# A transformer layer on eight cores: opening loads, residual products and stack loads in another order

## What was changed

- The opening slices of x and of the query and key weights are issued only when the slice two places before them has landed.
- The stacks of heads 8 to 15 are loaded head by head, with one semaphore for the even and one for the odd head of a pair, and two weight loads move from ahead of the attention loop into it.
- The spread of the last two groups of reciprocals is a product of split parts (high and low stacked on 8 partitions) in place of one float32 product.
- The last pair's copy out of PSUM is shared by ScalarE and VectorE, its row sums are stored first, and the two first weight mixes change place.
- The residual products of the third and fourth tile alternate with the last products of the output projection.

```diff
                 for k in range(KT):
+                    if k >= 2:
+                        sp.wait_ge(xo_ld[k - 2], 16)
+                        sp.wait_ge(wq_ld[k - 2], 16)
                     sp.dma_start(raw[0][:, k, :], io["xt"][0, :, k, :]).then_inc(xo_ld[k], 16)
                     if k == 0:
                         for half, loaded in zip(HALVES, (wq_ld[0], wq_half_ld)):
...
                         continue
                     sp.dma_start(raw[1][:, k, :], io["wqkv"][0, :, k, :]).then_inc(wq_ld[k], 16)
                 for k in range(KT):
+                    for done in ((wq_ld[2],), (wq_ld[3],), (wk_ld[0],), (wk_ld[1],))[k]:
+                        sp.wait_ge(done, 16)
                     sp.dma_start(raw[2][:, k, :], io["wqkv"][1, :, k, :]).then_inc(wk_ld[k], 16)
...
-                def load_pair(pair, row):
-
-                    slot, h4 = pair // 2 % 2, 2 * (pair % 2)
-                    heads = slice(2 * pair * DH, 2 * (pair + 1) * DH)
+                def load_head(h, row):
+
+                    rows = slice(row * DH, (row + 1) * DH)
                     for stacks, dram, part in ((qs, q_dram, (0, 0, 1)[row]), (ks, k_dram, (0, 1, 0)[row])):
-                        sp.dma_start(words(stacks[slot][row * DH:(row + 1) * DH, h4:h4 + 2, :]),
-                                     dram[part, heads, :].rearrange("(h r) n -> r h n", r=DH)
-                                     ).then_inc(qk_ld[pair % PAIRS], 16)
+                        sp.dma_start(words(stacks[h // 4 % 2][rows, h % 4, :]), dram[part, h * DH:(h + 1) * DH, :]
+                                     ).then_inc(head_ld[h % 2][h // 2 % PAIRS], 16)
...
+                    if pair == PAIRED - 1:
+                        sp.wait_ge(last_out, 1)
+                        for one in range(2):
+                            sp.dma_start(sum_cols[1][(row0 + one) * DH:(row0 + one + 1) * DH, :],
+                                         o_out[1][one * ODD_HEAD + DH:one * ODD_HEAD + VW, :]).then_inc(last_sums, 16)
                     for one in range(2):
                         dst = slice((row0 + one) * DH, (row0 + one + 1) * DH)
                         first = one * ODD_HEAD
-                        sp.dma_start(sum_cols[kt % 2][dst, :],
-                                     o_out[pair % 2][first + DH:first + VW, :]).then_inc(o_st[pair % 4], 16)
+                        if pair < PAIRED - 1:
+                            sp.dma_start(sum_cols[kt % 2][dst, :],
+                                         o_out[pair % 2][first + DH:first + VW, :]).then_inc(o_st[pair % 4], 16)
                         sp.dma_start(o_half[kt % 2][dst, :],
                                      o_out[pair % 2][first:first + DH, :]).then_inc(o_st[pair % 4], 16)
 
                 def load_inverse(kt):
 
-                    sp.wait_ge(inverse_done, kt + 1)
+                    sp.wait_ge(inverse_done, kt + 1 if kt < 2 else 3 * (kt - 1) + 2)
                     if kt >= 2:
                         sp.wait_ge(rows_full, AT[("inverse", kt - 2, 0)] + 1)
-                    sp.dma_start(sums[kt % 2], sum_cols[kt % 2]).then_inc(inverse_ld[kt % 2], 16)
+                    if kt < 2:
+                        sp.dma_start(sums[kt % 2], sum_cols[kt % 2]).then_inc(inverse_ld[kt % 2], 16)
+                        return
+                    for part in range(2):
+                        sp.dma_start(words(sums_parts[kt % 2][part * KT:(part + 1) * KT, :]),
+                                     words(inverse_part[kt % 2][part][:, :])).then_inc(inverse_ld[kt % 2], 16)
...
-                sp.wait_ge(bf_done, BUTTERFLY)
-                sp.dma_start(wd_raw[3], io["wd"][3]).then_inc(wd_ld[3], 16)
-                sp.wait_ge(consts_done, 1)
-                sp.dma_start(wo_raw, io["wout"]).then_inc(wo_ld, 16)
...
-                        for row in range(3):
-                            load_pair(pair + PAIRS, row)
+                        for one in range(2):
+                            for row in range(3):
+                                load_head(2 * (pair + PAIRS) + one, row)
+                    if g == 2 * PER_PAIR + 3:
+                        sp.wait_ge(bf_done, BUTTERFLY)
+                        sp.dma_start(wd_raw[3], io["wd"][3]).then_inc(wd_ld[3], 16)
+                    if g == 3 * PER_PAIR + 3:
+                        sp.wait_ge(consts_done, 1)
+                        sp.dma_start(wo_raw, io["wout"]).then_inc(wo_ld, 16)
...
+                low_wug(0)
                 for r in rots_at(0):
                     low_rot(r)
-                low_wug(0)
...
-                pair_out(PAIRED - 1)
+                act.wait_ge(pv_done, NT)
+                act.wait_ge(o_st[1], 128)
+                nc.scalar.copy(o_out[1][0:VW, :], psum[0:VW, OUT_BANKS[1] * BANK:OUT_BANKS[1] * BANK + QN]).then_inc(o_read, 1)
...
                 high_wug(0)
-                high_wug(1)
...
+                high_wug(1)
                 load_table(ACT.Silu)
...
                 def inverse(kt):
-                    for pair in (2 * kt, 2 * kt + 1):
-                        dve.wait_ge(o_st[pair % 4], 64 * (pair // 4 + 1))
+                    dve.wait_ge(o_st[2 * kt % 4], 64 * (kt // 2 + 1))
+                    if kt < KT - 1:
+                        dve.wait_ge(o_st[(2 * kt + 1) % 4], 64 * (kt // 2 + 1))
+                    else:
+                        dve.wait_ge(last_sums, 32)
                     nc.vector.reciprocal(sum_cols[kt % 2], sum_cols[kt % 2]).then_inc(inverse_done, 1)
+                    if kt >= 2:
+                        dve.wait_ge(inverse_done, 3 * (kt - 2) + 3)
+                        nc.vector.tensor_copy(inverse_part[kt % 2][0][:, :], sum_cols[kt % 2]).then_inc(inverse_done, 1)
+                        dve.wait_ge(inverse_done, 3 * (kt - 2) + 4)
+                        nc.vector.tensor_tensor(inverse_part[kt % 2][1][:, :], sum_cols[kt % 2],
+                                                words(inverse_part[kt % 2][0][:, :]),
+                                                ALU.subtract).then_inc(inverse_done, 1)
...
-                row_item(AT[("inverse", 2, 0)])
-                o_low(2)
...
+                row_item(AT[("inverse", 2, 0)])
+                dve.wait_ge(pv_done, NT - LAG)
+                mix(0)
+                dve.wait_ge(pv_done, NT)
+                dve.wait_ge(o_st[1], 128)
+                odd = slice(ODD_HEAD, ODD_HEAD + VW)
+                nc.vector.tensor_copy(o_out[1][odd, :], psum[odd, OUT_BANKS[1] * BANK:OUT_BANKS[1] * BANK + QN]
+                                      ).then_inc(last_out, 1)
+                o_low(2)
...
-                residual_low(0)
                 inverse(3)
-                for t in range(1, TT):
+                for t in range(TT):
                     residual_low(t)
-                dve.wait_ge(pv_done, NT)
-                mix(0)
                 n = AT[("inverse", 3, 0)]
                 dve.wait_ge(rows_full, n + 1)
...
-                mix(1)
...
                 inverse_std(TT - 1)
+                mix(1)
...
                     elif kind == "inverse":
-                        pe.wait_ge(inverse_ld[h % 2], 16 * (h // 2 + 1))
-                        mm = nc.tensor.matmul(out, select[:, :], sums[h % 2], start=True, stop=True)
+                        if h < 2:
+                            pe.wait_ge(inverse_ld[h], 16)
+                            mm = nc.tensor.matmul(out, select[0:KT, :], sums[h], start=True, stop=True)
+                        else:
+                            pe.wait_ge(inverse_ld[h % 2], 48)
+                            mm = nc.tensor.matmul(out, select_r[:, :], sums_parts[h % 2], start=True, stop=True)
                     else:
-                        if r == 0 and h % 2 == 0:
-                            pe.wait_ge(qk_ld[h // 2 % PAIRS], 144 + 96 * (h // (2 * PAIRS)))
+                        if r == 0 and h >= 2 * PAIRS:
+                            pe.wait_ge(head_ld[h % 2][h // 2 % PAIRS], 96)
+                        elif r == 0 and h % 2 == 0:
+                            pe.wait_ge(qk_ld[h // 2], 144)
...
-                for half in range(2):
-                    tiles = range(half * TT // 2, (half + 1) * TT // 2)
-                    for t in tiles:
-                        pe.wait_ge(res_done, t + 1)
-                        for part in range(2):
-                            nc.tensor.matmul(bank(t), eye_r[:, :], x_res[part][:, t, :], start=False, stop=False)
-                    pe.wait_ge(o_split, 2 + half)
-                    for t in tiles:
-                        product(t, KT - 1).then_inc(y_full, 1)
+                def residual(t):
+                    pe.wait_ge(res_done, t + 1)
+                    for part in range(2):
+                        nc.tensor.matmul(bank(t), eye_r[:, :], x_res[part][:, t, :], start=False, stop=False)
+
+                residual(0)
+                residual(1)
+                for t in range(TT):
+                    if t >= 2:
```

(28 more changed lines are left out.)

## What the kernel has to compute

```python
qkv = (x @ w_qkv).reshape(b, s, 3, 16, 32)          # x: 4 x 1024 x 512
q, k, v = qkv[:, :, 0] / sqrt(32), qkv[:, :, 1], qkv[:, :, 2]
attn = softmax(where(causal_mask, q @ k.T, -1e10))  # for each of 16 heads
x = layernorm(x + (attn @ v) @ w_out)
z = fwht(x * SU_ug) / 64                            # Walsh-Hadamard transform over 512
g = silu(z @ W_gate.T * scale_gate) * (z @ W_up.T * scale_up)      # 2048 wide
y = (fwht(g * SU_dp) / 64) @ W_down.T * scale_down
out = layernorm(x + y)
```

## The kernel as it stood

| what | before |
|---|---|
| time, median of 3 runs | 333.58 us (329.94 to 374.09) |
| the profiled execution's own time | 329.61 us |
| its span, slowest core | 326.9 us |
| TensorE busy | 311.9 us, 96% |
| VectorE busy | 178.1 us, 55% |
| ScalarE busy | 141.1 us, 43% |
| GpSimd busy | 177.9 us, 54% |
| HBM read, written | 26.80 MB, 5.24 MB |

### Its profile

The page is one execution under the profiler, slowest core; times in us unless marked ns, Lnnn a source line. Parts: engine busy times, 40 slices in busy tenths (PEclk is TensorE's granted clock), DMA queues, the critical chain, the costliest instruction groups (busy, mean ns, idle before and its releaser), DMA issues.

```text
span 326.5 us, 4326 instructions; the slowest of 8 cores (322.3 to 326.9 us)
## 1 busy us (share of the span) xinstructions
PE 311.9 (96%) x1581; PEld 230.5 (71%) x1581; DVE 178.1 (55%) x368; ACT 141.1 (43%) x209; POOL 177.9 (54%) x89
## 2 busy tenths in 40 slices
PE   4899999999999999999997999999999999999993
PEld 1688888876565555555665888888888888888882
DVE  0743616788666656662297777465564552322265
ACT  2235621215545545578648564545435444122210
POOL 4616299939999999991045075674665750000000
PEclk9699999999999999999999999999999999999998
DMA  5969999998735670132321042321311000000002
GB/s 66 294 168 210 397 216 222 263 276 295 199 87 113 133 157 18 26 123 83 97 66 65 23 164 73 112 83 64 128 67 64 0 2 0 0 2 1 1 32 96
DMA packets 14829, 36.63 MB, mean 112 GB/s; under 512 B 3844, under 2 KB 4696, under 8 KB 13784
## 3 DMA queue, kind: packets, MB, share of 16 engines
q1 hardware_dynamic: 14808, 36.36, 40.3%
HBM read 26.80 MB, written 5.24 MB: 98 GB/s over the span
## 4 chain that ended last, share of the span: by engine, by line
PE 86%; DVE 7%; DMA 3%; ACT 1%; SPq 1%; issue 1%; DVEq 0%
PE psum L1168 27%; PE psum L1075 11%; PE psum L1193 11%; PE psum L1004 8%; PE psum L971 7%; PE psum L1033 7%; PE psum L1057 6%; PE psum L1030 3%; DMA raw<-in_wqkv 2%; PE psum L1155 2%; PE psum L1061 1%; PE psum L1138 1%; DVE x_own_res_lo L849 1%; PE psum L995 1%; DVE stats L884 1%; DVE wug_mixed L845 1%
## 5 line engine op out<-in xcount | busy, mean ns | idle before, releaser
L1168 PE MATMUL psum<-xt,wug_part 128*128 128x512 f32 x384 | 90.1, 390 | 0.0
L1168 PEld LDWEIGHTS psum<-xt,wug_part 128*128 128x128 f32 x384 | 72.1, 188 | 15.6
L555 POOL TENSOR_TENSOR wug_part<-wug_mixed,wug_part 128x1024 fp32r<-128x1024 f32 x16 | 39.2, 2455 | 45.0 <-ACT wug_part L627 45.0
L634 ACT ACTIVATE probs<-psum 128x1024 f32<-128x1024 f32 (+1 forms) x40 | 37.6, 940 | 34.8 <-PE psum L1061 34.6
L797 DVE CUSTOM_DVE_ANT_0 masked_rows<-psum,row_mask 128x256 f32<-128x256 f32 (+1 forms) x64 | 34.2, 557 | 17.5 <-PE psum L1004 16.3
L1193 PE MATMUL psum<-wd_hi,h_part 128*128 128x512 f32 (+1 forms) x136 | 39.9, 376 | 0.0
L1075 PE MATMUL psum<-probs,v_all 128*33 128x512 f32 (+7 forms) x256 | 38.4, 413 | 0.0
L1004 PE MATMUL psum<-k_stacks,q_stacks 96*128 96x512 f32 (+1 forms) x96 | 36.9, 413 | 0.1
L845 DVE TENSOR_TENSOR wug_mixed<-wug_raw 128x512 f32<-128x512 f32 x32 | 30.6, 999 | 0.3 <-POOL wug_part L555 0.3
L910 DVE SCALAR_TENSOR_TENSOR hidden<-psum,ws_ug,silu 128x512 f32<-128x512 f32 x16 | 12.0, 752 | 34.3 <-PE psum L1168 32.8
L561 POOL TENSOR_TENSOR rot_part<-wd_raw,rot_part 128x512 fp32r<-128x512 f32 x16 | 21.1, 1320 | 15.2 <-ACT rot_part L656 15.2
(11 more groups left out here) (112 smaller groups left out, 423.6 us busy)
## 6 DMA issues: line engine op xcount, KB each, us to landing
wug_raw<-in_wug SPq DMA_DIRECT2D x16, 512.0 KB, 3.4
wd_raw<-in_wd SPq DMA_DIRECT2D x4, 1024.0 KB, 10.9
q_stacks<-q_parts SPq DMA_DIRECT2D x24, 128.0 KB, 3.8
k_stacks<-stage_k SPq DMA_DIRECT2D x24, 128.0 KB, 3.8
k_stacks<-k_parts SPq DMA_DIRECT2D x12, 256.0 KB, 5.0
q_parts<-stage_q SPq DMA_DIRECT2D x4, 512.0 KB, 11.0
k_parts<-stage_k SPq DMA_DIRECT2D x2, 1024.0 KB, 8.4
raw<-in_wqkv SPq DMA_DIRECT2D x7, 256.0 KB, 7.5
```

What stands on the lines that cost most here:

```text
L555: nc.gpsimd.tensor_tensor(wug[f % 3][1], mixed_of(f), words(wug[f % 3][0]), ALU.subtract).then_inc(wug_done, 1)
L634: nc.scalar.activation(probs[g % NP][:, 0:n], bank(2 * (g % 2), n), ACT.Exp, scale=SCALE).then_inc(exp_done, 1)
L1168: mm = nc.tensor.matmul(bank(banks[f % 2]), wug[f % 3][wp][:, which, k, :], xt[xp][:, k, :], start=n == 0 and x == 0, stop=n == KT - 1 and ...
```

## Timing with the edit

Slower: a run takes 3.0% more time than it did.

The changed kernel takes 340.67 us (median of 4 runs, 339.53 to 343.34), 1.0305 times the kernel before (95% interval 1.0258 to 1.0352). It is slower by 3%. Every ratio here is formed from executions in which neither die (cores 0 to 3, 4 to 7) ran slower as a whole and the time lay within 1.5% of that kernel's fastest, which leaves few executions of some kernels. The profiled execution took 340.56 us, and its slowest core has a span of 338.6 us.

The account below looks back on a forecast made before the run. TensorE, busy 96%, was taken to bound the kernel nearly throughout. End of attention 2.9 us and opening 0.5 us, together 3.4 us off the profiled 329.61, were given as 326.3 us, range 322.5 to 330.3.

Parts of the forecast that it names:

- the end of attention: From the reciprocal-sum spreads to the last statistics: four savings on TensorE's path, 0.8 + 0.8 + 0.6 + 0.7 = 2.9 us.
- the opening: First query slices: issuing slices only two places ahead leaves the first transfers fewer rivals, 0.5 us, uncertain either way.
- The step that failed: Attention loop: head-by-head loads and later weight loads lie off the path, since TensorE's waits show none; no time counted.
- The two spreads: End of attention: the last two reciprocal-sum spreads, 1.12 us each, become single-pass products, each giving back about 0.8 us.
- the wait of 0.60 us: TensorE's wait before 170.30: removed because the first weight mix now stands ahead of the normalisation; 0.6 us.
- The last term: After the last products: second weight mix off the first statistics' path, residual products alternated; about 0.7 of 4.46 us saved.
- the reciprocals come sooner than TensorE needs them: Last attention copy, 1.18 us for two: shared by two engines, sums leaving first, so reciprocals are early; no separate saving.
- The rival named: Opening: a round trip per slice starves TensorE some 5 us, kernel takes 331.5 us; no chance of its own given.

## Looking back

### Why the prediction was wrong

The prediction was 326.3 us, slightly faster; measured were 340.67 us, 1.0305 times before. It summed what the change gives at the end of attention (2.9 us) and in the opening (0.5 us), and took the rest to cost nothing. (Its own terms, 3.4 us off 329.61, give 326.2.) The main cause of the slowdown is in that rest: a 1 MB weight load, moved into the attention loop, stands in the DMA queue ahead of the 4 KB row maxima that TensorE needs to begin the fifth pair of heads, and TensorE waits for them on all eight cores. On the slowest core that wait was 3.07 us, and TensorE's clock stood at half for 15.3 us behind it. When only the order was turned round, with the two moved weight loads issued behind the row maxima of the fifth and the sixth pair and all else of the change kept, the wait at the fifth pair vanished on all cores and the time fell from 1.0305 to 1.0091 of before.

- **The step that failed.** "The head-by-head loads and the later weight loads lie off the path, since the view of TensorE's waits shows none for them." That view tells what was late in the old order. It doesn't tell how near to late a load is, nor what a load put ahead of it does. In the kernel before, the row maxima of the fifth pair had 6.8 us from issue (107.34) to use (114.12). In the changed kernel they were issued 5.4 us after they were ready, and landed 6.07 us later; TensorE waited 3.07 us on the slowest core and 0.8 to 3.2 us on all eight. The view was not empty on every core either. In the kernel before, three of the eight waited 0.2 to 1.1 us for the stacks of the later pairs, as here on core 4:

```profile
PE psum L1004 <- DMA k_stacks<-k_parts: 1.1, 1, 1.1
```

In the changed kernel no core has that wait, nor has any when only one of the two load changes is kept. So the changes took away a wait of up to 1.1 us for the stacks and made one of up to 3.2 us for the row maxima.

- **Which of the two loads.** The bytes of the weights make the row maxima late, and not the number of issues. With the weight loads alone back ahead of the loop, the wait was gone on all cores and the ratio was 1.0083, though the stacks were still loaded in twelve pieces. With the stack loads alone back in six pieces and the weights in the loop, the maxima went out 2.6 us after they were ready and took 12.32 us to land on core 5. Of the queue the Trainium skill ("DMA: Bandwidth & Descriptors", "Queues, rings and completion order") says that "on each SDMA engine descriptors are consumed in ring order". These runs agree: the small load landed late with the megabyte ahead of it, and in time with the megabyte behind it or long past.
- **The price of a wait.** The prediction priced waits at their length. On core 5 the two new waits, 1.48 and 3.07 us, are 4.5 us; behind them TensorE ran at 0.50 of its clock for 10.3 and 15.3 us, with products twice as long. That core came to the output projection 13.6 us later than before. By its marks it lost 13.9 us from the first attention tile on: 3.9 us behind the first of these waits, 3.1 us in the second, and 7.0 us behind that. The price is not the same on every core. Core 1 waited longest at the fifth pair, 3.23 us, had a mean clock of 0.96 from 100 to 140 us, and ended at 326.5 us; core 3 waited 0.8 us, kept its clock, and ended at 319.9 us.

```profile
114.65 0.73 PE L1103 MATMUL psum<-q_stacks,k_stacks 97*128 97x512 f32 x2 [3.23 <-DMA q_stacks<-neg_row]
```

Why core 5 lost so much more than core 1 behind waits of like length stays open. The Trainium skill ("TensorE: Matmul & The Clock Gate", "What's actually happening") has a full and a half level of that clock, set by how busy TensorE has been. The trace agrees with both levels, 1.00 and 0.50.

- **The opening.** The forecast was 0.5 us from an earlier start; TensorE did start earlier, by 3.0 us on the slowest core. It was all but gone at the first attention tile, 72.27 us against 72.63. On most cores it turned round: the median over the eight cores of that tile's start went from 70.8 to 72.6 us. The prediction's term stopped at the first products and did not follow the loads behind them. The slices of the key weights now wait for one another in the same queue, and the load of the rest of x stands behind them. On core 0 it was issued at 18.77 us in place of 15.63 and reached ScalarE at 28.70 in place of 22.14, and TensorE stood 5.01 us. Timeline of core 0 after:

```profile
18.77 0.43 SPq L378 DMA_DIRECT2D raw<-in_xt  x1
...
28.70 2.18 ACT L622 CAST x_part<-raw 128x512 fp32r<-128x512 f32 x4 [3.47 <-DMA raw<-in_xt]
...
34.48 7.76 PE L1076 MATMUL psum<-x_part,wk_part 128*128 128x512 f32 x25 [5.01 <-POOL x_part L536]
```

and ScalarE's of core 0 before:

```profile
22.14 2.19 ACT L600 CAST x_part<-raw 128x512 fp32r<-128x512 f32 x4 [5.18 <-DMA raw<-in_xt]
```

- **How much the opening costs is not settled.** With the opening loads alone undone the kernel took 1.0223 of before against 1.0305, and these intervals overlap a little. That it is the opening which eats what the end of attention gives, once the weight load is out of the way (1.0091 of before), is argued from the traces: waits for the rest of x of 0.2 to 4.2 us on seven of the eight cores of that kernel, where one core alone waited before, 1.0 us. With the opening loads alone undone no core waits for it. Waits for the first pair's row maxima are not the opening's alone: with only the end of attention changed, one core waited 1.99 us for them.
- **The end of attention was nearly right in size.** Forecast were 2.9 us in four terms. The two spreads gave about 0.6 us each (0.49 and 0.47 in place of 1.12) where 0.8 was forecast, the wait of 0.60 us is gone, and the last statistics come 0.5 us sooner after the last products, where 0.7 was forecast. Their sum is about 2.4 us. The last term had two causes in the forecast, the second weight mix and the order of the residual products, and no run separates them. That the reciprocals come sooner than TensorE needs them held on all cores of the changed kernel, but in four of the variants one or two cores waited 0.2 to 1.2 us for them. In the time of a kernel the gain is not shown: with the end of attention alone changed there is a single time, 327.88 us against a median of 328.97.
- **The rival named was not the one that came.** It had TensorE starve between the throttled opening slices for 5 us and the kernel take 331.5 us; on the slowest core the first 48 products ran in 12.87 us without a wait between them. The loss came from what stood behind them in the queue and, mainly, from a load that the prediction had put off the path.

### What to carry to other kernels

Before a large load is moved, look for the small loads that will be issued behind it, and count the time from their issue to their use: a view of waits that is empty says only that they were in time so far, and only on the core that it shows. On a kernel that TensorE bounds, price a new wait at its length plus what its clock may lose behind it, on the worst of all cores. And follow an earlier start to the next point where all must meet: here 3.0 us at the first product were 0.4 us at the first attention tile.

### What the runs showed of the hardware

A wait of 1.48 us, in a TensorE that was otherwise busy, had 10.3 us at a clock of 0.50 behind it, and one of 3.07 us had 15.3 us. Length alone does not decide: in the same kernel another core waited 3.23 us and had a mean clock of 0.96 from 100 to 140 us. With the opening undone, one core waited 1.50 us and had a mean clock of 0.70 from 100 to 140 us, another waited 2.76 us and had 0.91, and cores that waited under 1 us at that tile kept 1.00 there. A load of 4 KB took 6.07 us from issue to its user behind 1 MB and twelve stack loads, and 12.32 us behind the same megabyte with the stacks in six.
